# First two weight tiles computed together while x arrives, and the first masks and weights loaded in parts

### What does this kernel compute?

```python
# x: (2, 4096, 4096) fp32
# layer 1: block-masked product (blocks 32 x 32)
block_mask = mask.reshape(nb, 32, kb, 32).astype(float32).sum(axis=(1, 3)) > 0
w_masked = weight * repeat(block_mask)                    # 4096 x 4096
x = x + einsum('bsk,nk->bsn', layernorm(x), w_masked)
# layer 2: base product and low-rank experts, top 2 of 8 by a router
xn = layernorm(x)
combine = normalised top-2 of softmax(xn @ W_router.T)
h = einsum('nd,erd->ner', xn, A)                          # R = 16
expert_out = einsum('ner,eor->no', h * combine, B) * 2
out = x + xn @ W_base.T + b_base + expert_out
```

### Which lines change?

Mask 1 and the weights of tile 1 (in quarters) are loaded after six chunks of x instead of twelve and sixteen. From the eleventh chunk on TensorE computes tile 1 beside tile 0, after catching up with 20 of its 32 steps. ScalarE copies both results to SBUF in fp32, into the room that x1 tiles 17 to 20 take later, and they are evicted from there after tiles 5 and 6. The factors are made during tiles 2 and 3. Masks 2, 3 and 4 are loaded, summed and compared in 3, 2 and 2 parts, interleaved with the quarters of their weights; the mask's layout in memory is turned for that, and the weights of tiles 5 to 8 also land and are masked in quarters. From tile 5 on a mask is summed one tile ahead instead of two. The router's and the second norm's sums take the x1 tiles in a new order.

```diff
-NXM = 12
+NXA = 6
+NQ = 8
+ORDER = [2, 3, 4, 5, 0, 6, 1] + list(range(7, NT))
+
+
+
+MASK_PARTS = ((2, 0, 1), (2, 1, 2), (2, 2, 4), (3, 0, 2), (3, 2, 4), (4, 0, 2), (4, 2, 4))
+
+
+PART_AT = {(2, 4): 1, (2, 13): 2, (2, 28): 3, (3, 10): 4, (3, 27): 5, (4, 6): 6}
+STATS_AT = {5: 0, 7: 2, 9: 4, 11: 6, 12: 8, **{n: n - 3 for n in range(13, NT, 2)}}
...
+        raw = [x1flat[:, (17 + 2 * i) * TC:(19 + 2 * i) * TC].bitcast(F32) for i in range(2)]
...
+            def load_mask_part(n, q0, q1):
+                g.wait_ge(sRed, parts_summed(n - 2))
+                cols = slice(1024 * q0, 1024 * q1)
+                g.dma_start(MK[:, n % 2, cols], mk_in[n, :, cols], max_dma_last_dim=8192).then_inc(sMp[n, q0], 16)
...
-            def load_quarters(n):
-                for q in range(4):
-                    g.dma_start(W[:, n, 1024 * q:1024 * (q + 1)], w1_in[n, :, 1024 * q:1024 * (q + 1)],
+            def load_quarters(n, quarters):
+                if n >= NWB:
+                    g.wait_ge(sP, n - NWB + 1)
+                for q in quarters:
+                    cols = slice(1024 * q, 1024 * (q + 1))
+                    g.dma_start(W[:, n % NWB, cols], w1_in[n, :, cols],
                                 max_dma_last_dim=8192).then_inc(sWq[n - 1][q], 16)
 
             load_mask(0)
             load_w1(0)
-            for c in range(NXM):
+            for c in range(NXA):
                 load_x(c)
             load_mask(1)
-            for c in range(NXM, NXC):
+            load_quarters(1, range(4))
+            for c in range(NXA, NXC):
                 load_x(c)
-            load_quarters(1)
-            load_mask(2)
-            load_quarters(2)
-            for n in range(3, NT):
+            for n, q0, q1 in MASK_PARTS:
+                load_mask_part(n, q0, q1)
+                load_quarters(n, range(q0, q1))
+            for n in range(5, NT):
                 load_mask(n)
-                load_w1(n)
+                if n <= NQ:
+                    load_quarters(n, range(4))
+                else:
+                    load_w1(n)
...
+            def set_aside(n):
+
+                a.wait_ge(sP, n + 1)
+                a.activation(as3(raw[n]), pieces3(n), AF.Copy).then_inc(sEv, 1)
...
+            set_aside(0)
             deviation(0)
+            set_aside(1)
...
+            def add_rows(n, q0, q1):
+                m = MK[:, n % 2, 1024 * q0:1024 * q1].rearrange("p (q c) -> p q c", c=1024)
+                for w in (512, 256, 128, 64):
+                    own(v.tensor_tensor(m[:, :, 0:w], m[:, :, 0:w], m[:, :, w:2 * w], op=ALU.add))
+                if n >= 2:
+                    v.wait_ge(sBd, parts_summed(n - 2))
+                v.tensor_tensor(ms[:, n % 2, 32 * q0:32 * q1].rearrange("p (q c) -> p q c", c=32),
+                                m[:, :, 0:32], m[:, :, 32:64], op=ALU.add).then_inc(sRed, 1)
...
             def evict1_psum(n):
                 slot = n % 2
-                v.wait_ge(sP, n + 1)
-                if n >= 1:
-                    v.wait_ge(sX1, n)
-                v.scalar_tensor_tensor(as3(tt_[:]), as3(nbc[:]), colsum(slot), pieces3(slot),
-                                       op0=ALU.mult, op1=ALU.add).then_inc(sEv, 1)
+                i = ORDER.index(n)
+                if i >= 1:
+                    v.wait_ge(sX1, i)
+                if n < 2:
+                    v.wait_ge(sEv, n + 1)
+                    own(v.scalar_tensor_tensor(tt_[:, 0:T], nbc[:, 0:T], raw[n][:, T:T + 1], raw[n][:, 0:T],
+                                               op0=ALU.mult, op1=ALU.add))
+                else:
+                    v.wait_ge(sP, n + 1)
+                    v.scalar_tensor_tensor(as3(tt_[:]), as3(nbc[:]), colsum(slot), pieces3(slot),
+                                           op0=ALU.mult, op1=ALU.add).then_inc(sEv, 1)
 
             def evict1_sum(n):
-                v.wait_ge(sEv, n + 1)
+                if n >= 2:
...
-            compare_quarters(1)
-            mask_quarters(1, (0, 1))
+            compare_all(1)
+            mask_quarters(1, range(4))
+
+            reduce_part(0)
             variance(0)
-            mask_quarters(1, (2, 3))
+            compare_part(0)
+            mask_quarters(2, (0,))
+            reduce_part(1)
+            compare_part(1)
+            mask_quarters(2, (1,))
+            reduce_part(2)
+            compare_part(2)
+            mask_quarters(2, (2, 3))
             factors(0)
+            reduce_part(3)
+            compare_part(3)
+            mask_quarters(3, (0, 1))
             factor_rows(0)
-            reduce_mask(2)
+            reduce_part(4)
+            compare_part(4)
+            mask_quarters(3, (2, 3))
             v.wait_ge(sCa, 2)
-            evict1_psum(0)
-            compare_quarters(2)
-            mask_quarters(2, (0, 1, 2, 3))
+            evict1_psum(2)
             v.wait_ge(sCa, 4)
-            evict1_sum(0)
-            reduce_mask(3)
-            evict1_psum(1)
-            mask_weights(3)
-            evict1_sum(1)
+            evict1_sum(2)
+            reduce_part(5)
+            compare_part(5)
+            mask_quarters(4, (0, 1))
+            reduce_part(6)
+            compare_part(6)
+            mask_quarters(4, (2, 3))
+            evict1_psum(3)
+            evict1_sum(3)
             v.wait_ge(sWr, 16)
             own(v.tensor_copy(wrs[:, :, 0:8], wr32.rearrange("p (k c) -> p k c", c=8)))
             v.tensor_reduce(wsum[:], wrs[:, :, 0:8].rearrange("p k c -> p c k"), axis=AX.X,
                             op=ALU.add).then_inc(sIni, 1)
-            reduce_mask(4)
-            for n in range(3, NT + 1):
-                if n >= 3:
-                    evict1_psum(n - 1)
-                    evict1_sum(n - 1)
-                if n + 1 < NT:
-                    mask_weights(n + 1)
-                if n + 2 < NT:
-                    reduce_mask(n + 2)
+            for n in range(5, NT + 1):
+                if n < NT:
+                    reduce_mask(n)
+                if n <= NQ:
+                    compare_all(n)
+                    mask_quarters(n, range(4))
+                elif n < NT:
+                    mask_weights(n)
+                evict1_psum(n - 1)
+                evict1_sum(n - 1)
+                if n in (6, 7):
+                    evict1_psum(n - 6)
+                    evict1_sum(n - 6)
+                if n == 7:
+
+                    v.wait_ge(sX1, 7)
+                    v.memset(X1[:, :, T:TC], 1.0).then_inc(sIni, 1)
...
             def keep_busy(count):
 
 
+                t.wait_ge(sEv, 1)
                 for _ in range(count):
-                    t.matmul(psl[1][:, 0:512], bdb[:], X[:, 0, 0:512], start=True, stop=True, skip_group_check=True)
+                    t.matmul(psl[0][:, 0:512], bdb[:], X[:, 0, 0:512], start=True, stop=True, skip_group_check=True)
...
+            def early_tile(n, kt):
+                if n == 1 and kt % 8 == 0:
+                    t.wait_ge(sMq, kt // 8 + 1)
+                ins = mm3(n, n, kt, X, kt == 0, kt == NT - 1)
+                if kt == NT - 1:
+                    ins.then_inc(sP, 1)
+
             for c in range(NXC):
                 t.wait_ge(sX[c], 16)
                 for kt in (2 * c, 2 * c + 1):
-                    ins = mm3(0, 0, kt, X, kt == 0, kt == NT - 1)
-                if c == NXC - 1:
-                    ins.then_inc(sP, 1)
-                if c == NXM + 2:
+                    early_tile(0, kt)
+                if c == NXA + 3:
                     block_sums(1)
+                if c == NXA + 4:
+                    for kt in range(2 * c):
+                        early_tile(1, kt)
+                if c >= NXA + 4:
+                    for kt in (2 * c, 2 * c + 1):
+                        early_tile(1, kt)
                 for kt in (2 * c, 2 * c + 1):
                     t.wait_ge(sSq, kt + 1)
                     stat4(onesb[:, 0:32], X, kt % 2, kt, kt == 0, kt == NT - 1).then_inc(sS1, 1)
-                if NXM <= c < NXC - 1:
-                    keep_busy(5)
-
-            for n in range(1, NT):
+            turn_stats(0)
+            block_sums_part(0)
+            keep_busy(8)
+
+            for n in range(2, NT):
                 slot = n % 2
-                if n >= 3:
-                    t.wait_ge(sMk, n - 1)
-                if n >= 2:
-                    t.wait_ge(sEv, n - 1)
+                if n > NQ:
+                    t.wait_ge(sMk, n - NQ + 1)
+                t.wait_ge(sEv, n - 1)
                 for kt in range(NT):
-                    if n < 3 and kt % 8 == 0:
+                    if n <= NQ and kt % 8 == 0:
                         t.wait_ge(sMq, 4 * (n - 1) + kt // 8 + 1)
                     ins = mm3(slot, n, kt, X, kt == 0, kt == NT - 1)
-                    if n == 1 and kt == 3:
-                        turn_stats(0)
-                    if n == 1 and kt == 16:
+                    if (n, kt) in PART_AT:
+                        block_sums_part(PART_AT[n, kt])
```

(149 more changed lines are left out.)

9 lines of the change are left out of this document (removed).

### Where does the old version spend its time?

How to read it: one execution, slowest core, us unless ns; L and a number is a source line. 1 busy time by engine, 2 the same in 40 slices (tenths; PEclk the granted TensorE clock), 3 DMA queues, 4 the chain that set the end, 5 groups by cost and what they waited for, 6 DMA issues and landing times.

```text
span 1023.9 us, 15402 instructions; the slowest of 8 cores (1018.7 to 1023.9 us)
## 1 busy us (share of the span) xinstructions
PE 973.4 (95%) x6699; PEld 629.5 (61%) x6699; DVE 430.8 (42%) x488; ACT 74.8 (7%) x79; POOL 84.6 (8%) x124
## 2 busy tenths in 40 slices
PE   0659899999999999999999999999999999999998
PEld 0226566666666666666666666666666666666665
DVE  3015666666556765576524322222222212221223
ACT  1642000000000000000002000000000000000000
POOL 7000111100110011001000000000000000000000
PEclk9979999999999999999999999999999999999999
DMA  9999999999999999999448266555665566556611
GB/s 134 167 163 168 171 170 169 168 170 153 149 145 146 142 149 145 145 150 146 79 77 125 46 141 124 95 108 106 125 100 106 104 124 107 102 103 122 113 52 42
DMA packets 36867, 129.22 MB, mean 126 GB/s; under 512 B 2496, under 2 KB 3136, under 8 KB 36800
## 3 DMA queue, kind: packets, MB, share of 16 engines
q0 software_dynamic: 31616, 111.16, 71.2%
q1 hardware_dynamic: 5184, 17.08, 4.3%
HBM read 222.60 MB, written 16.78 MB: 234 GB/s over the span
## 4 chain that ended last, share of the span: by engine, by line
PE 88%; DMA 6%; another core or an unknown queue 4%; DVE 1%; issue 0%; POOL 0%; DVEq 0%; POOLq 0%
PE pslot L460 84%; DMA W<-w_in 6%; PE pslot L598 1%; PE pslot L623 1%; PE pstat L478 1%; DVE W L294 0%; PE pmisc L472 0%; POOL MK L170 0%; DVE MK L263 0%; PE pmisc L492 0%; DVE MK L264 0%; PE pstat L510 0%; DVE tt__51 L448 0%; DVE X L451 0%
## 5 line engine op out<-in xcount | busy, mean ns | idle before, releaser
L460 PE MATMUL pslot<-X,W 128*128 128x342 bf16 x6144 | 921.6, 309 | 22.4 <-DMA X<-xt_in 19.0
L460 PEld LDWEIGHTS pslot<-X,W 128*128 128x128 bf16 x6144 | 596.5, 98 | 335.7 <-issue 34.5
L431 DVE SCALAR_TENSOR_TENSOR tt__51<-nbc,pslot 128x1026 f32<-128x1026 f32 x31 | 39.9, 1288 | 313.4 <-PE pslot L598 313.4
L329 DVE SCALAR_TENSOR_TENSOR tt__51<-nbc,pslot 128x1026 f32<-128x1026 f32 x32 | 41.2, 1288 | 118.8 <-PE pslot L460 118.8
L294 DVE TENSOR_TENSOR W<-W,mb 128x4096 bf16<-128x4096 bf16 x30 | 68.8, 2292 | 10.2 <-DMA W<-w_in 5.3
L243 ACT ACTIVATE sq<-X 128x1024 bf16<-128x1024 bf16 x32 | 33.8, 1057 | 413.4 <-PE pstat L478 266.8
L263 DVE TENSOR_TENSOR MK<-MK 128x2048 bf16<-128x2048 bf16 x32 | 39.0, 1219 | 55.7 <-DMA MK<-mk_in 55.7
L209 POOL DMA_DIRECT2D W<-w_in x32 | 22.8, 713 | 444.9 <-PE pslot L598 389.2
L170 POOL DMA_DIRECT2D MK<-mk_in x32 | 23.2, 725 | 345.9 <-DVE ms L269 345.0
L437 DVE SCALAR_TENSOR_TENSOR X<-uu__52,cst,X 128x1024 f32<-128x1024 f32 x31 | 39.8, 1285 | 5.1 <-DVE uu__52 L434 4.7
L335 DVE TENSOR_TENSOR X<-uu__52,X 128x1024 bf16<-128x1024 f32 x32 | 39.2, 1225 | 3.3
(11 more groups left out here) (96 smaller groups left out, 146.1 us busy)
## 6 DMA issues: line engine op xcount, KB each, us to landing
W<-w_in POOLq DMA_DIRECT2D x62, 1024.0 KB, 12.8
MK<-mk_in POOLq DMA_DIRECT2D x32, 1024.0 KB, 12.0
yt_out<-X SPq DMA_DIRECT2D x31, 512.0 KB, 8.4
X<-xt_in POOLq DMA_DIRECT2D x16, 512.0 KB, 38.6
W<-w_in POOLq DMA_DIRECT2D x8, 256.0 KB, 71.5
W<-a_in POOLq DMA_DIRECT2D x1, 1024.0 KB, 10.3
X<-b_in POOLq DMA_DIRECT2D x1, 1024.0 KB, 16.6
yt_out<-X SPq DMA_DIRECT2D x2, 171.0 KB, 2.4
```

What stands on the lines that cost most here:

```text
L329: v.scalar_tensor_tensor(as3(tt_[:]), as3(nbc[:]), colsum(slot), pieces3(slot), op0=ALU.mult, op1=ALU.add).then_inc(sEv, 1)
L431: v.scalar_tensor_tensor(as3(tt_[:]), as3(nbc[:]), colsum(slot), pieces3(slot), op0=ALU.mult, op1=ALU.add).then_inc(sFe, 1)
L460: ins = t.matmul(piece(slot, c), lhs(i, kt), src[:, kt, PC * c:PC * (c + 1)], start=start, stop=stop, skip_group_check=True)
```

### How fast was the old version?

| | us |
|---|---|
| median of 3 runs | 1024.28 (1023.89 to 1026.37) |
| profiled execution | 1025.41 |
| its span, slowest core (core 5) | 1023.9 |
| cores, lowest to highest | 1018.7 to 1023.9 |
| TensorE busy | 973.4 (95%) |
| VectorE busy | 430.8 (42%) |
| TensorE waiting for x | 19.0 in 11 waits, the longest 7.0 |

### Faster or slower?

Run time stayed within half a per cent, up by 0.37%.

| | before | after |
|---|---|---|
| median of 10 runs each, us | 1024.03 | 1027.50 |
| ratio, 95% interval | | 1.0037 (1.0028 to 1.0047) |
| profiled execution, us | 1025.41 | 1027.61 |
| its span, slowest core, us | 1023.9 (core 5) | 1026.1 (core 2) |
| spans of the eight cores, us | 1018.7 to 1023.9 | 1022.4 to 1026.1 |

The change makes the kernel slower by 3.5 us. (In some executions one die ran at a lower clock; they are left out of every ratio but not of the medians, which without them would be lower by up to 0.5 us.)

What follows compares the result with a forecast made beforehand. DMA was taken to bound the kernel until about 115 us, TensorE after. Tile 3's earlier start and the regained clock gave 2 us, deferred statistics took 1 back; the sum was put at 1 to 3 us less: 1021.5 us, range 1013 to 1027.

Steps and rivals of the forecast that it cites:

- 2 us gained by the start of tile 3: Tile 3 starts near 113.5 us instead of 114.5, and 1 us lost to a low clock behind it is regained.
- 1 us back: The pair of statistics that lay in tile 3 before is only deferred, which gives back 1 us of the gain.
- this delay of x: Weights 1, 1 MB or about 6.2 us at 168 GB/s, come ahead of x, whose last chunk lands near 85 us.
- the times up to tile 3: Eleventh chunk near 69 us, tiles 0 and 1 end near 95, tile 2 starts near 99, tile 3 near 113.5.
- TensorE and not the arrival of x would set the pace from the eleventh chunk on: At the eleventh chunk: 60 matmuls to catch up, 8.6 us, then six chunks of about 2.8 us each.
- a clock of 0.90: Behind tile 3's start in the kernel before: 98 matmuls in 15 us where 105 would fit, counted as 1 us.
- smaller parts and the evictions set aside fit VectorE's idle time: On VectorE, the smaller parts and set-aside evictions were claimed to fit its idle time; no us were given for them.
- 168 GB/s for all of them: The load rate behind the estimate that 1 MB of weights 1 takes about 6.2 us.
- 0.142 us for a matmul: From about 115 us on: 702 matmuls in 100 us, so a tile of 96 costs 13.7 us.
- The rival in the forecast: TensorE idles some 14 us, clock stays low while catching up, tile 2 starts 5 us later: 1028 us; slower by over 0.3%: 0.18.

### Why was the prediction wrong?

The forecast was 1021.5 us, 1 to 3 us faster. Measured were 1027.50 us against 1024.03, ratio 1.0037 (1.0028 to 1.0047), above the range. The terms as written add up to less than the forecast says: 2 us gained by the start of tile 3 and 1 us back make 1, while 1021.5 stands 2.8 us under the 1024.3 that was known then.

**The main cause.** Loading weights 1 ahead of ten of the sixteen chunks of x costs more than computing tile 1 early, as it is done here, gives back. Put alone into the kernel before, that order of the loads (with mask 1 moved up too, from twelve chunks to six) makes it 1028.75 us against 1024.04, 4.7 us slower. The wait for x grows from 18.4 to 19.5 us by core, the longest 6.7 to 7.9, to 25.3 to 27.6, the longest 14.5 to 16.6; what it saves is a part of one wait for weights 3, 0.8 to 3.2 us before and 0.5 to 0.6 in that run. The full change takes 1027.50, so the overlap of tile 1 and everything else bring back some 1.2 us. The forecast had this delay of x in its sum; it went wrong in what it set against it.

**Right: the times up to tile 3.** I forecast the eleventh chunk near 69 us, the end of tiles 0 and 1 near 95, and the starts of tile 2 near 99 and of tile 3 near 113.5. The trace of the slowest core has 69.09, 93.1, 97.37 and 112.7. That TensorE and not the arrival of x would set the pace from the eleventh chunk on was right too: 72 matmuls without a pause, then five more chunks of 2.44 us each, where one arrives every 3.1 us (an estimate: 512 KB at 168 GB/s). The 15.6 us of waiting ahead of the seventh chunk go unused. With the first 12 steps of tile 1 put into that wait, the turning of the sums comes about 6 us earlier and the kernel takes 1025.54 us.

**Wrong step 1: the 2 us gained by the start of tile 3, taken from one core.** The sum set 114.5 us before against 113.5 after, and added 1 us for a clock of 0.90. Those rows are of core 5, the slowest. Its wait of 2.7 us and the lower clock behind it were shared by core 4 alone (3.2 us); the six others waited 0.8 to 1.8 us at a clock of 1.00. Tile 3 of the kernel before, on core 5 and then on core 2, which ended at 1018.9 us:

```profile
114.73 10.94 PE L460 MATMUL pslot<-X,W 128*128 128x342 bf16 x63 [2.71 <-DVE W L294]
```

```profile
111.60 9.41 PE L460 MATMUL pslot<-X,W 128*128 128x342 bf16 x63 [1.20 <-DVE W L294]
```

In the median of the cores tile 3 starts at 113.4 us before and at 112.3 after: 1.1 us gained in place of 2.

**Wrong step 2: nothing counted for the tiles behind that start.** The sum stops at the start of tile 3 and adds only the deferred pair of statistics. The block sums in tile 8 start at 190.05 us before, behind 9 of its 32 steps, and at 198.8 after, behind 21, in the median of the cores. At 0.44 us a step the tile starts at 186.1 and at 189.6. So tiles 3 to 7 take 72.7 us before and 77.3 after, 4.6 us more, and the start of tile 8 is 3.5 us late; the pair of statistics that is still owed there adds 0.55 us later (the forecast had 1). The largest part of the 4.6 us is 2.3 us of waits for mask sums, which the forecast put at nothing with "smaller parts and the evictions set aside fit VectorE's idle time". VectorE has the time, 39 of 50 us busy from 150 to 200, but not at the right moment. Evictions stand ahead of mask sums in its order, and TensorE waits 2.3 us for those sums, the same on every core. With the sums moved ahead of the evictions and nothing else altered, those waits vanish and the changed kernel takes 1024.96 us, 2.5 us less. A second part has no term in the sum: the matmuls that spread the factors over the partitions run in tile 1 before and in tile 3 after, in four groups such as this one:

```profile
114.58 0.39 PE L610 MATMUL pstat<-r3b,pickb 48*128 48x128 bf16 x4
114.91 1.94 PE L544 MATMUL pslot<-X,W 128*128 128x342 bf16 x12
```

Each delays the product by 0.33 us, 1.3 us together. Two smaller waits come to 0.3 us, and one pair of statistics less ahead of tile 8 takes 0.55 off; some 1.2 us of the 4.6 are not accounted for.

**Missed: the price of more, smaller loads.** The forecast took 168 GB/s for all of them. From 80 to 100 us the change moves 152 GB/s, a mean over the cores, where the kernel before moves 168. In the changed kernel no wait of TensorE behind 86 us has a load in it, but the two repairs together (tile 1 into the wait, sums ahead of evictions) gave 1025.14 us and not some 1023: VectorE waited for mask 5 for 0.3 to 4.3 us by core. With neighbouring weight quarters joined into one load as well the kernel took 1021.12 us, 2.8 us under the kernel before and 4.0 under the same two repairs with the quarters; about half of the 4.0 us were there already when the sums of x were turned, as x came earlier behind weights 1 in one load. Weights 3 to 8 in quarters, put alone into the kernel before, cost 2.0 us (interval 0.5 to 3.2) and bring the rate from 172 to 161 GB/s from 100 to 120 us. What holds the rate down from 80 to 100 us is not shown: joining the weights left it at 157, and the masks in parts were not tried alone. The Trainium skill, DMA: Bandwidth & Descriptors, section Bandwidth, advises loads of 1 MiB or more for 75% of the peak rate; the trace agrees in the direction, since a whole tile is 1,024 KB written and a quarter 256 KB.

**A size that was off without harm.** I took 0.142 us for a matmul, from a stretch with statistics in it that run beside each other. A plain tile of 96 takes 14.09 us in the second product, from its start to that of the next instruction, 0.147 us each. By the Trainium skill, TensorE: Matmul & The Clock Gate, section "Wait — 56ns, not 53.3ns?", a matmul costs its columns at 2.4 GHz and 2.5 ns more, which would be 145 ns for 342 columns as an estimate; the trace is 2 ns above that.

**The rival in the forecast** was that TensorE idles some 14 us, the clock stays low through the catching up, and tile 2 starts 5 us later, for 1028 us. The time came out near it and so did the idling (15.6 us), the rest did not, so that the agreement is luck. Behind the 15.6 us of standing still the clock was 0.50 on the slowest core (50 to 60 us, the lower level of 1.2 GHz), but 0.84 from 60 to 70, 0.98 from 70 to 80 and 1.00 behind that; the catching up of 72 matmuls ran in 11.32 us, where 0.147 us each would make 10.6, and tile 2 started at 97.37, not at 104.

What stays open: joining the loads without the other two edits was not run, nor the masks in parts alone, nor the change without its early load of weights 1.

### What carries over to other kernels?

Work moved ahead to fill a wait has to lie in the wait. Here its operands were loaded ahead of the data that everything waits for, which widened the hole, and the work was done behind the hole. Take the start of a stage from all cores and not only from the slowest one, whose bad luck looks like something that a change can win, and follow the sum to a point behind which both kernels do the same. On an engine that works in order, a sum that the limiting engine waits for goes ahead of an eviction that nobody waits for yet, and loads are split only where the first part is wanted early.

### What did the runs show that was not expected?

Splitting loads of the same bytes lowered the rate by up to 6% (161 / 172): with weights 3 to 8 in quarters and all else as before from 172 to 161 GB/s (100 to 120 us, mean over the cores), from 170 to 168 (120 to 140) and from 170 to 164 (140 to 160). The quarters of weights 1 show the same: from 30 to 50 us, with no such quarters, the kernel before has 168 GB/s; with the quarters moved there it is 162, and with weights 1 in one load there 168 again. With masks and weights both in parts it was 152 against 168, from 80 to 100 us.

The waits of TensorE behind 86 us were equal on all eight cores to 0.1 us (4.6 us) once no load took part in them, while the kernel before, with one load in its chain, had 0.8 to 3.2 us. In this case equal waits on all cores came from an order within the core, unequal ones had a load in their chain.
